# Cross-attention layer: the store of a group's contexts as one copy or as two

**Profile.** The page is one execution under the profiler, slowest core; times in us unless marked ns, Lnnn a source line. Parts: engine busy times, 40 slices in busy tenths (PEclk is TensorE's granted clock), DMA queues, the critical chain, the costliest instruction groups (busy, mean ns, idle before and its releaser), DMA issues.

```text
span 1354.4 us, 26047 instructions
## 1 busy us (share of the span) xinstructions
PE 1204.9 (89%) x6656; PEld 648.0 (48%) x6656; DVE 936.1 (69%) x1870; ACT 846.5 (62%) x1574; POOL 559.9 (41%) x644
## 2 busy tenths in 40 slices
PE   4698988999898989898989898999898885999998
PEld 3353444444443444444444444444443334788887
DVE  6677777777767776777777776777776744566664
ACT  3176757666666666666666675767675665566764
POOL 4353637273626272727272635464523023112221
PEclk9698999999989898999899998999898997999999
DMA  4717474756565656564747565656555622212221
GB/s 140 141 37 118 100 150 104 134 123 116 130 105 126 109 124 111 123 114 121 114 122 117 126 114 132 105 137 101 125 98 109 124 75 72 94 62 93 81 74 63
DMA packets 75409, 147.76 MB, mean 109 GB/s; under 512 B 15985, under 2 KB 19569, under 8 KB 73329
## 3 DMA queue, kind: packets, MB, share of 16 engines
q1 hardware_dynamic: 70080, 145.27, 51.1%
q10 hardware_dynamic: 5296, 2.11, 0.6%
HBM read 53.49 MB, written 42.47 MB: 71 GB/s over the span
## 4 chain that ended last, share of the span: by engine, by line
PE 60%; DMA 15%; ACT 8%; SPq 7%; DVE 4%; issue 4%; ACTq 2%; POOL 0%; POOLq 0%; DVEq 0%
PE pv_ps L1061 14%; PE a_bank L1050 8%; PE a_bank L999 7%; DMA stacks<-m_both 7%; SPq L341 6%; ACT probs L657 6%; PE d_bank L1040 5%; DMA stacks<-parts 5%; PE d_bank L1027 5%; PE a_bank L1118 4%; PE a_bank L1007 3%; PE pv_ps L1139 2%; PE d_bank L1139 2%; PE a_bank L1123 2%; DVE neg_max L782 1%
## 5 line engine op out<-in xcount | busy, mean ns | idle before, releaser
L782 DVE TENSOR_REDUCE neg_max<-d_bank 128x1 f32<-128x512 f32 x1024 | 652.1, 683 | 222.0 <-PE d_bank L1040 219.0
L657 ACT ACTIVATE probs<-a_bank 128x512 f32<-128x512 f32 x1024 | 546.1, 608 | 258.8 <-PE a_bank L1050 221.8
L1040 PE MATMUL d_bank<-stacks 48*128 48x512 f32 x1024 | 395.9, 488 | 55.3 <-DMA stacks<-parts 50.1
L1050 PE MATMUL a_bank<-stacks 50*128 50x512 f32 x1024 | 377.4, 459 | 17.8 <-DMA stacks<-m_both 15.7
L1061 PE MATMUL pv_ps<-probs,v_ones 128*32 128x512 f32 x2048 | 291.6, 643 | 35.6 <-ACT probs L657 35.6
L1050 PEld LDWEIGHTS a_bank<-stacks 50*128 50x128 f32 x1024 | 173.5, 196 | 210.0 <-ACT probs L657 103.1
L1040 PEld LDWEIGHTS d_bank<-stacks 48*128 48x128 f32 x1024 | 176.2, 198 | 90.3 <-issue 49.5
L504 POOL CAST ln_parts_k<-ln_k 128x512 fp32r<-128x512 f32 x30 | 18.4, 613 | 281.0 <-ACT ln_k L632 230.1
L1061 PEld LDWEIGHTS pv_ps<-probs,v_ones 128*32 128x32 f32 x2048 | 41.3, 110 | 130.5 <-ACT probs L657 83.8
L717 ACT ACTIVATE stacks<-a_bank,b_col 128x512 fp32r<-128x512 f32 x64 | 44.2, 691 | 70.0 <-PE a_bank L1123 69.6
L1118 PE MATMUL a_bank<-stacks,w_parts 128*128 128x512 f32 x256 | 72.4, 405 | 2.1 <-ACT stacks L705 2.1
(11 more groups left out here) (111 smaller groups left out, 1598.8 us busy)
## 6 DMA issues: line engine op xcount, KB each, us to landing
stacks<-parts SPq DMA_DIRECT2D x384, 128.0 KB, 4.7
ctx_scratch<-pv_sb SPq DMA_DIRECT2D x64, 256.0 KB
kv_in<-in_ctx_dram SPq DMA_DIRECT2D x16, 512.0 KB, 5.0
x_in<-in_x_dram SPq DMA_DIRECT2D x16, 512.0 KB, 5.2
q_scratch<-ln_q SPq DMA_DIRECT2D x16, 512.0 KB, 5.1
ctx_raw<-ctx_scratch SPq DMA_DIRECT2D x32, 256.0 KB
inv_sum<-inv_scratch SPq DMA_DIRECT2D x32, 256.0 KB
q_res<-q_scratch SPq DMA_DIRECT2D x16, 512.0 KB, 5.9
```

What stands on the lines that cost most here:

```text
L657: act.activation(probs[:, s % 2, j, :], a_tile("sc", b, s, j)[:, :], ACT.Exp, scale=SCALE).then_inc(a_taken, 1)
L782: dve.tensor_reduce(neg_max[:, g % 2, column(j ^ 1, c):column(j ^ 1, c) + 1], d_tile("mx", b, q, j)[:, :], AX_X, ALU.max, negate=True).the ...
L1040: pe.matmul(ps[:, :], q_rows[:, c * P:(c + 1) * P], k_rows, start=True, stop=True).then_inc(d_made, 1)
L1050: pe.matmul(ps[:, :], k_rows[:, c * P:(c + 1) * P], q_rows, start=True, stop=True).then_inc(a_made, 1)
```

**Timings so far.**

| what | value |
|---|---|
| time, median of 3 runs | 1361.21 us (1361.17 to 1367.91) |
| the profiled execution: its time, its span | 1356.2 us, 1354.4 us |
| mean granted TensorE clock | 0.933 |
| PE busy | 1204.9 us (89%) |
| DVE, ACT, POOL busy | 936.1, 846.5, 559.9 us |
| chain that ended last: PE, DMA, SyncE's queue | 60%, 15%, 7% |
| stores `ctx_scratch<-pv_sb` | 64 of 256 KB |

**Computes.**

```python
q  = layer_norm(transpose(zt_prev + pos_enc))         # [16, 512, 256]
kv = layer_norm(transpose(za + pos_enc))
Q, K, V = split(q @ Wq), split(kv @ Wk), split(kv @ Wv)   # 16 heads of 16
attn = einsum('bhqd,bhkd->bhqk', Q, K) / sqrt(16)
ctx  = einsum('bhqk,bhkd->bhqd', softmax(attn), V)
r = merge_heads(ctx) @ Wo + q
h = layer_norm(r)
out = transpose(gelu(h @ W1 + b1) @ W2 + b2 + r)
```

**Modification.**

`ctx_dram[b]` has 16 heads of 32 rows of 512. A group's heads are two neighbours in the first eight and the two at the same place in the last eight. One copy with a destination of 2 x 64 x 512 becomes two copies of 64 x 512, each from 64 partitions. The semaphore counts 32 for a group where it counted 16.

```diff
 def store_pv(b, g):
     wait_apart(sp, pv_taken, b * NG + g + 1)
-    sp.dma_start(ctx_dram[b].rearrange("(t g u) r n -> g t (u r) n", t=CT, g=NG)[g],
-                 pv_sb[:, g % 2, :]).then_inc(pv_stored[g], DMA)
+    for t in range(CT):
+        first = t * HPT + g * CT
+        sp.dma_start(ctx_dram[b, first:first + CT].rearrange("u r n -> (u r) n"),
+                     pv_sb[t * HALF:(t + 1) * HALF, g % 2, :]).then_inc(pv_stored[g], DMA)

 def load_ctx(b):
     for g in range(NG):
-        wait_apart(sp, pv_stored[g], (b + 1) * DMA)
+        wait_apart(sp, pv_stored[g], (b + 1) * CT * DMA)
...
 def take_pv(b, g):
     act.wait_ge(pv_made, b * STEPS + (g + 1) * KC)
     if g >= 2:
-        act.wait_ge(pv_stored[g - 2], (b + 1) * DMA)
+        act.wait_ge(pv_stored[g - 2], (b + 1) * CT * DMA)
     elif not zero(b):
-        act.wait_ge(pv_stored[g + 2], b * DMA)
+        act.wait_ge(pv_stored[g + 2], b * CT * DMA)
```

**Estimate beforehand.** PE was taken to bound the loop over the sequences, busy 89% of the span. From 1361 us, 27 for the fill, 16 for the maxima and 6 for the clock were subtracted, giving 1312 us, range 1255 to 1345.

**Effect.** Run time went down by 2.8%.

The changed kernel takes 1321.94 us in the median (1320.57 to 1324.10, 4 runs), beside 1361.19 us for the kernel before (1348.38 to 1367.91). The ratio is 0.9724, with a 95% interval of 0.9651 to 0.9797: faster by 2.8%. Times here are medians over all runs, ratios are of fast runs alone, a run over 1.5% above the fastest of its kernel being called slow. The runs also lie much closer together than before. The two profiled spans, 1354.4 and 1318.8 us, differ by 35.6 us.

The account below looks back on a forecast made before the run.

Parts of the forecast that it names:

- the store sat on two engines: Old store running alone, 609 to 610 us: DMA share 0.13, two engines of 16, about 5.1 us for 256 KB.
- The copies of maxima into `stacks`: PE's wait for `stacks<-m_both`, 19 times for 15.7 us: copies to gain about 1 us each, 16 us.
- The fill: Copies behind `stacks<-parts`, needing all 16 engines: freed from the store's two, to land 1.7 us earlier, 16 times, 27 us.
- The stall: PE's stop for the fill, taken as 3.1 us, of which some 1.7 us were to go.
- Keeping the clock up: After PE's stop for the fill: a shorter stop might avoid some half-speed time; counted as 6 us.
- two chances in five of up to 60 us: Chance given that the shorter stop keeps the clock up, shortening half-speed time some 4 us a sequence.
- The 13 us at half clock: Behind the stop for `stacks<-parts`: about 13 us at half speed a sequence, to become some 4 us shorter.
- The further issues on SyncE: 64 more store issues on SyncE's queue at 0.64 us each, 41 us, mostly in idle time.

**Why the prediction was right, and where its sizes were off.**

The main cause: the old store, whose destination had an outer dimension of two, ran on two of the 16 DMA engines, and at 51 GB/s 256 KB hold those two for about 5 us; beside it copies on which PE waits came late. Alone in its stretch the old store showed a DMA share of 0.13. Two copies of half the size, but with a destination that is again 2 x 32 rows with a gap, brought that share, an 8.5 us wait for the last group's store and 1350.1 us back (ratio to the kernel before 0.992); with the same gap and four copies of 32 rows the kernel took 1321.4 us (ratio 0.977, on another chip). The traces also record every update of a copy's semaphore: 3 for each old store and for each of the gapped copies, 16 for each copy of a store in the changed kernel and for each of the four. The copies that read the contexts back, from a source with an outer dimension of eight, show 9. Read as one update from each engine and one for all the rest, these are 2, 16 and 8 engines. The Trainium skill, "DMA: Bandwidth & Descriptors", section "Why a DMA increments its semaphore by 16 and not by 1", states that a transfer uses the largest number of engines up to 16 that divides the outermost sizes of both sides; by that rule two for the old store and 16 for the new ones, and the traces agree, by the share of 0.13 and by these counts.

The forecast was 1312 us within 1255 to 1345; 1321.9 us were measured. Point by point:

- That the store sat on two engines, read from a share of 0.13, was right.
- The copies of maxima into `stacks` were to give 16 us. PE's waits for them fell from 15.7 to 3.2 us, so 12.5 us. These copies have 3 semaphore updates each, as the old store has: their destination is two partitions, so they too run on two engines. That these are the store's two would explain why 8 KB took 6.6 us behind it, but it isn't shown. Alone the saving was worth little: with only the third group's store split these waits fell to 5.3 us, the wait for the fill, the six copies of queries and keys into `stacks`, rose from 50.1 to 59.0 us, and the kernel took 1357.2 us beside 1363.5 (ratio 0.996).
- The fill was to land 1.7 us earlier, no longer held on the store's two engines, 16 times, for 27 us. This term was mis-sized, and its mechanism isn't what the traces show. In the mean of 13 sequences the fill took 9.5 us from the first issue to the last landing and takes 9.1 now, so 0.4 us less, and all of that is issue: the six issues on SyncE's queue took 6.0 us and take 5.2, while from the last issue to the last landing it was 3.5 us and is 3.9. PE's waits for it fell from 50.1 to 44.5 us, by 5.6 us. The stall was also overrated: 3.1 us was the mean over 16 waits, and one of them, at the start, is 8.2 us; most lay between 2.3 and 3.2 us and fell to 2.3.
- Keeping the clock up was given 6 us, though the prediction's own two chances in five of up to 60 us would be 24. PE's busy time fell by 15.6 us at the same number of matmuls, and by the records of the granted clock the time at half clock fell from 184 to 150 us. The 13 us at half clock that were read from one sequence did not hold for all: the mean was 8.2 us, and is 6.8.
- Left out of the sum: the part behind the attention loop. There PE waits for the last sequence's contexts, which wait for the last group's store; that wait fell from 8.6 to 3.7 us and the stretch from 318.6 to 308.4 us, of which 4.1 us are PE's busy time. With the first three stores split the loop was nearly as short as after the change but this stretch stayed 319.2 us, and the kernel took 1333.6 us.
- The further issues on SyncE cost nothing that shows, as forecast; four copies a store were as fast as two.

The spans differ by 35.6 us: 15.6 are PE's busy time and 20.0 its idle time. Of the idle time, 12.5 us went at the maxima, 5.6 at the fill and 4.9 behind the loop, and 3.0 us came back elsewhere. The forecast had 49 us. So it was right about the store and the copies that gain by it, but that its sum came near is in part luck: 21 us too much for the fill and 3.5 for the maxima stand against 10 too little for the clock and 5 for the end. Not settled: what shortens the stretches at half clock; why a store on two engines lengthens the issue of the fill; and why, with the last group's store alone split, the loop of the profiled execution is 12.0 us longer, all of it PE's busy time.

**What to carry to other kernels.**

When a transfer takes long for its bytes, find a stretch where it runs alone and read the DMA share: 0.13 of 16 engines means two, and the shape of its access pattern is the first suspect; more, smaller copies can be the faster ones if each spreads over all engines. Price such a change at each wait for a copy beside it, not at the wait for the transfer itself, from several sequences and not from one, and look at the part behind the loop separately. An engine's idle time and that of its weight loads at the same stop are one wait and count once. Of two stops in the same cycle, one can take back what is gained at the other: here the store that delays the maxima gave 0.4% alone, those that delay the fill 0.9%, and all three 1.5%; these ratios are too rough to say whether the gains add.

**What the runs showed of the hardware.**

The number of semaphore updates of a copy tells its engines without a stretch in which it runs alone: 16 for a copy of 64 or of 32 rows in one run, 9 with an outer dimension of eight, 3 with one of two.

In the shown sequences PE stood still for 3.2 us and then ran about 13 us at half clock before the change, and for 2.3 us and then about 7 us after it. The length of the stop alone doesn't set this: in the kernel before, a stop of 2.8 us, at 171 us, was followed by only 3 us at half clock, and one of 2.8 us, at 367 us, by 14 us (by the records of the granted clock). What else decides was not tried.

The scatter between runs went down with the change, which had not been forecast: the kernel before ranged over 19.5 us in the 4 runs beside the changed one, which ranged over 3.5 us in 4; the one with four copies a store ranged over 5.1 us in 4, the kernel before beside it over 28.8 us in 7. With only the first two groups' stores split it was still 37 us in 10 runs.
